# A linear-attention mixture of experts: experts that begin on half blocks, a k and v product in two halves, and a state of 32 columns

**Profiler page.** The page is one execution under the profiler, slowest core; times in us unless marked ns, Lnnn a source line. Parts: engine busy times, 40 slices in busy tenths (PEclk is TensorE's granted clock), DMA queues, the critical chain, the costliest instruction groups (busy, mean ns, idle before and its releaser), DMA issues.

```text
span 1167.6 us, 26189 instructions
## 1 busy us (share of the span) xinstructions
PE 1038.3 (89%) x8982; PEld 761.3 (65%) x8982; DVE 903.1 (77%) x2107; ACT 639.1 (55%) x1575; POOL 510.4 (44%) x477
## 2 busy tenths in 40 slices
PE   6876888799998889999998988979998999899997
PEld 4554566566675567667675766757775777677774
DVE  6884677799985668877798787898888887877764
ACT  2543434455553456666565564746665666555563
POOL 2074144503334441322212226858886554456551
PEclk9988899999998899999999899999999999899998
DMA  9996133323332332222222124331633043214320
GB/s 303 356 383 103 55 119 109 112 73 106 103 108 93 97 93 70 72 71 70 71 70 66 55 70 135 93 102 34 172 102 96 16 141 97 61 52 135 89 83 19
DMA packets 87057, 124.17 MB, mean 106 GB/s; under 512 B 11280, under 2 KB 70160, under 8 KB 82832
## 3 DMA queue, kind: packets, MB, share of 16 engines
q1 hardware_dynamic: 76688, 97.30, 27.9%
q0 software_dynamic: 10240, 25.18, 7.5%
HBM read 71.32 MB, written 51.13 MB: 105 GB/s over the span
## 4 chain that ended last, share of the span: by engine, by line
PE 57%; DVE 22%; ACT 10%; issue 5%; another core or an unknown queue 5%; DMA 0%; POOL 0%; DVEq 0%; SPq 0%; ACTq 0%; POOLq 0%
PE wide L1451 7%; PE bank L1426 7%; PE bank L1511 6%; PE bank L1713 5%; PE wide L1703 5%; PE bank L1703 5%; DVE epp L1789 4%; PE bank L1495 4%; DVE kvw L1796 3%; PE bank L1503 2%; PE bank L1440 2%; PE bank L1413 2%; ACT epp L1764 1%; DVE att L1553 1%
## 5 line engine op out<-in xcount | busy, mean ns | idle before, releaser
L1666 POOL TENSOR_TENSOR kvw<-kvw,hq 128x512 f32<-128x512 f32 x128 | 170.6, 1332 | 150.4 <-ACT kvw L1756 150.0
L261 POOL DMA_INDIRECT routed_rows<-hq,idxs x128 | 130.0, 1016 | 240.0 <-DVE att L1553 105.7
L921 POOL DMA_INDIRECT gst<-attended_rows,idxs x128 | 135.4, 1058 | 211.6 <-DVE att L1553 108.3
L1553 DVE SCALAR_TENSOR_TENSOR att<-reach,endrel,wide 128x1024 f32<-128x1024 f32 x152 | 194.5, 1280 | 40.4 <-PE wide L1451 25.2
L1789 DVE TENSOR_TENSOR epp<-kvw,epp 128x512 fp32r<-128x512 f32 x160 | 144.3, 902 | 77.8 <-ACT epp L1764 75.6
L1713 PE MATMUL bank<-epp,w2p 128*128 128x512 f32 x480 | 162.0, 447 | 9.2 <-DVE epp L1789 9.2
L1764 ACT ACTIVATE epp<-kvw 128x512 fp32r<-128x512 f32 x160 | 100.8, 630 | 94.5 <-DVE kvw L1796 94.4
L1703 PE MATMUL bank<-hp,w1p 128*128 128x512 f32 x480 | 139.0, 398 | 0.0
L1703 PE MATMUL wide<-hp,w3p 128*128 128x512 f32 x480 | 138.1, 397 | 0.0
L1426 PE MATMUL bank<-kvw,turned 128*128 x304 | 131.6, 515 | 3.7 <-ACT turned L1316 1.6
L1451 PE MATMUL wide<-turned,kx 32*128 32x128 f32 x2432 | 114.4, 300 | 18.8 <-DVE att L1553 11.8
(11 more groups left out here) (264 smaller groups left out, 1858.0 us busy)
## 6 DMA issues: line engine op xcount, KB each, us to landing
hq<-weight_rows SPq DMA_DIRECT2D x16, 2048.0 KB
rows<-routed_rows SPq DMA_DIRECT2D x76, 256.0 KB
routed_rows<-zero SPq DMA_DIRECT2D x2, 7168.0 KB
attended_rows<-ob SPq DMA_DIRECT2D x76, 128.0 KB
routed_rows<-zero SPq DMA_DIRECT2D x1, 5120.0 KB, 19.3
out<-fin SPq DMA_DIRECT2D x16, 256.0 KB, 2.4
routed_rows<-hq,idxs POOLq DMA_INDIRECT x128
gst<-attended_rows,idxs POOLq DMA_INDIRECT x128
```

The costliest lines, as they stand in the source:

```text
L261: pool.indirect_dma_start(hs[s], bass.IndirectOffsetOnAxis(idxs[:, t, k:k + 1], 0), hq[:, t, :], None, bounds_check=BLOCKS[s] * P - 1, oob ...
L921: pool.indirect_dma_start(gst[:, u, k, :], None, orow[s], bass.IndirectOffsetOnAxis(idxs[:, t, k % TOPA:k % TOPA + 1], 0), bounds_check=BL ...
L1553: dve.scalar_tensor_tensor(out=att[:, n % 2, :, :], in0=reach[:, :, :].rearrange("p a c -> p (a c)").unsqueeze(1) .to_broadcast([P, 4, 2 * ...
L1666: pool.tensor_tensor(g, g, rows_of(1 - b % 2, n, n + 1), ALU.mult).then_inc(s_eu, 1)
```

**Timings so far.**

| what | value |
|---|---|
| median of 3 runs | 1172.76 us (1167.66 to 1175.07) |
| profiled execution, its own time | 1169.33 us |
| span of the profiled execution | 1167.6 us, mean granted TensorE clock 0.965 |
| busy, share of the span | TensorE 89%, VectorE 77%, ScalarE 55%, GpSimd 44% |
| chain that ended last, by engine | TensorE 57%, VectorE 22%, ScalarE 10% |
| moved by DMA | 124.17 MB, mean 106 GB/s |

**Computes.**

```python
logits = jnp.einsum('bsd,ed->bse', x, gate_w)
rw, sel = jax.lax.top_k(softmax(logits), K)          # E = 8, K = 2
...                                                  # rows sorted by (sequence, expert), at most CAP = 256 of each
q = jnp.einsum('ebtc,kc->ebtk', xe, q_w)
k = jnp.einsum('ebtc,ekc->ebtk', xe, k_w)            # weights of the expert
v = jnp.einsum('ebtc,ekc->ebtk', xe, v_w)
q = (q @ fmq1_w.T) * (q @ fmq2_w.T); k = (k @ fmk1_w.T) * (k @ fmk2_w.T)   # per head
def step(Sst, qkv):                                  # chunks of 64 rows
    attn = jnp.einsum('bihd,bjhd->bhij', qb, kb) * causal
    intra = jnp.einsum('bhij,bjhe->bihe', attn, vb)
    inter = jnp.einsum('bihd,bhde->bihe', qb, Sst)
    Sst = Sst + jnp.einsum('bjhd,bjhe->bhde', kb, vb)
    return (Sst, intra + inter)
```

**Modification.** Every expert of a group now begins on a multiple of 64 rows (GRAIN), which makes 36, 52 and 52 blocks, 140 in all. A block can hold rows of two experts, one in each half. So the k and v product of a block is two products of 64 rows each, to the output partitions 0 to 63 and 64 to 127. The first takes its weights by a register as before; the second takes them from a ring of four buffers, which SyncE fills by one transfer per block (128x384 floats, on chip to on chip, at an address from a register). The state is kept as 128x32: two heads side by side for each group of 32 partitions, made by four products and used by four products per block, and masked by a new small tile `pairm`. Block counts come from a rounding instead of a comparison with a list of steps. The zero tile has 512 columns instead of 1024. The steps among the slots get other numbers.

```diff
-BLOCKS = tuple(-(-(NT * TOPA * n + E - 1) // 4) * 4 for n in SUPER)
+BLOCKS = tuple(-(-(NT * TOPA * n * P + (E - 1) * GRAIN) // (2 * P)) * 2 for n in SUPER)
...
-ZW = 1024
+ZW = 512
...
-        CHOOSE, COUNTS, BASES, SEGMENTS = 1, (8,), 11, 15
-        TABLE = {1: 17, 2: 34}
+        CHOOSE, COUNTS, BASES, SEGMENTS = 15, (22,), 24, 28
+        TABLE = {1: 2, 2: 37}
...
-                chained(dve, dve.tensor_tensor(cn, upto[:, size - 1, :].unsqueeze(2).to_broadcast([P, E, size]),
-                                               steps128[:, 0:size].unsqueeze(1).to_broadcast([P, E, size]), ALU.is_gt))
-                chained(dve, dve.tensor_reduce(nk, cn, AX.X, ALU.add))
+                chained(dve, dve.tensor_scalar(nk, upto[:, size - 1, :], 0.5 * (GRAIN - 1), ROUND, ALU.add, ALU.add))
+                chained(dve, dve.tensor_scalar(nk, nk, -ROUND, None, ALU.add))
...
-        J1 = [C0[1] + 38 + PERIOD * b for b in range(NB)]
+        J1 = [C0[1] + 30 + PERIOD * b for b in range(NB)]
...
+        GATE = 12
+        FIRST_LATE = sum(j - GATE < NBK for j in J1)
...
-        sh = tb("sh", [P, 2, P])
-        kf, km, qm, sm = (hq[:, 4 * i:4 * i + 4, 0:D] for i in range(4))
+        sh = tb("sh", [P, 2, 2 * DK])
+        kf, km, qm = (hq[:, 4 * i:4 * i + 4, 0:D] for i in range(3))
+        sm = hq[:, 12:16, 0:2 * DK]
...
+        def second_of(n):
+            t, cols = (4, slice(D, ROW)) if n < C0[1] else (4 * NT, slice(0, D))
+            return hq[:, t + n % 4 * 3:t + n % 4 * 3 + 3, cols]
...
-                    begin, end = max(C0[s - 1] - 6, 0), C0[s] - 14
+                    begin, end = (C0[s - 1] - 6, C0[s] - 14) if s > 1 else (-2, C0[s] - 12)
...
+            def second_weights(n):
+                if n % 4 == 0:
+                    sp.wait_ge(s_tab, sum(n >= c for c in C0[:NS]))
+                    sp.load(second, expert[GRAIN:GRAIN + 1, n:n + 4])
+                w = sp.snap(second[n % 4], min_val=0, max_val=(E - 1) * KV)
+                if n >= 4:
+                    sp.wait_ge(s_kv, n - 3)
+                sp.dma_start(second_of(n), kvw[:, bass.ds(w, KV)].rearrange("p (a c) -> p a c", c=P)).then_inc(s_wb[n % 4], 16)
...
             for h in range(-3, PAIRS):
                 if 3 <= h + 6 < PAIRS:
                     load(h + 6)
+                for n in (2 * h + 8, 2 * h + 9):
+                    if n < NBK:
+                        second_weights(n)
                 if here(h):
                     store(h)
-                b = at(-18, 2 * h)
+                b = at(-GATE, 2 * h)
...
-                pe.matmul(bank[1][:, 0:KV], turned[:, n // 2 % 3, 0, n % 2, :], kvw[:, bass.ds(w, KV)], start=True,
-                          stop=True).then_inc(s_kv, 1)
+                pe.matmul(bank[1][0:GRAIN, 0:KV], turned[:, n // 2 % 3, 0, n % 2, 0:GRAIN], kvw[:, bass.ds(w, KV)],
+                          start=True, stop=True)
+                pe.wait_ge(s_wb[n % 4], 16 * (n // 4 + 1))
+                pe.matmul(bank[1][GRAIN:P, 0:KV], turned[:, n // 2 % 3, 0, n % 2, GRAIN:P], second_of(n),
+                          start=True, stop=True).then_inc(s_kv, 1)
...
-                pe.matmul(bank[1][:, 3 * P:4 * P], km[:, m % 4, :], vx[:, m % 6, :, 0:DK], start=True,
-                          stop=True).then_inc(s_st, 1)
+                for p in range(4):
+                    mm = pe.matmul(bank[1][32 * p:32 * p + 32, 3 * P:3 * P + 2 * DK],
+                                   km[:, m % 4, 32 * p:32 * p + 32], vx[:, m % 6, 2 * p:2 * p + 2, 0:DK],
+                                   start=True, stop=True)
+                mm.then_inc(s_st, 1)
...
-                pe.matmul(bank[2][:, n % 2 * P:(n % 2 + 1) * P], sm[:, (n + 3) % 4, :], qm[:, n % 4, :],
-                          start=(n % 2 == 0), stop=True, skip_group_check=True)
+                for p in range(4):
+                    r = slice(32 * p, 32 * p + 32)
+                    pe.matmul(bank[2][r, n % 2 * P:(n % 2 + 1) * P], sm[r, (n + 3) % 4, :], qm[r, n % 4, :],
+                              start=(n % 2 == 0), stop=True, skip_group_check=True)
...
-                dve.tensor_tensor(sh[:, m % 2, :], bank[1][:, 3 * P:4 * P], headm[:, :],
-                                  ALU.mult).then_inc(s_sh, 1)
+                dve.tensor_tensor(sh[:, m % 2, :], bank[1][:, 3 * P:3 * P + 2 * DK],
+                                  pairm[:, :, :].rearrange("p a d -> p (a d)"), ALU.mult).then_inc(s_sh, 1)
```

More of the change, by code:

```diff
@@ L28 @@
 KV = 3 * P
+GRAIN = 64
 SUPER = (4, 6, 6)
-BLOCKS = tuple(-(-(NT * TOPA * n + E - 1) // 4) * 4 for n in SUPER)
+BLOCKS = tuple(-(-(NT * TOPA * n * P + (E - 1) * GRAIN) // (2 * P)) * 2 for n in SUPER)
 NS = len(SUPER)
@@ L82, in adaln_block @@
         parity = sb("parity", [P, 2])
+        pairm = sb("pairm", [P, 2, DK])
         reach = sb("reach", [P, 2, P])
@@ L139, in adaln_block @@
         spare = work[:, 2:4, :].rearrange("p a c -> p (a c)")
-        CHUNKS = (2, 4, 4)
-        ROWS = tuple(n // c for n, c in zip(BLOCKS, CHUNKS))
-        assert all(r * c == n and r * b * E <= 1024 for r, c, n, b in zip(ROWS, CHUNKS, BLOCKS, SUPER))
+        CHUNKS = (2, 3, 3)
+        ROWS = tuple(-(-n // c) for n, c in zip(BLOCKS, CHUNKS))
+        assert all(r * b * E <= 1024 for r, b in zip(ROWS, SUPER))
         tiny = choice[:, :, :, :].rearrange("p a t e -> p (a t e)")
@@ L146, in adaln_block @@
         nblk, base = (tiny[:, 544 + 32 * i:544 + 32 * i + NS * E].rearrange("p (s e) -> p s e", e=E) for i in range(2))
-        steps128 = tiny[:, 608:608 + NT * max(SUPER)]
         before = wq[:, :, :, :].rearrange("p b e i -> p (b e i)")[:, 0:E * E].rearrange("p (e f) -> p e f", e=E)
@@ L187, in chosen @@
             return selb_late[:, NT * (B0[s0] - B0[2]):NT * (B0[s1] - B0[2]), :]
-        MASKS = 17 + 2 * NS
+        MASKS = 16 + 2 * NS
         IDENT, HEADM, NW1 = 2, 5, 6 + 6 + 10
@@ L196, in adaln_block @@
         COUNT = 5
-        CHOOSE, COUNTS, BASES, SEGMENTS = 1, (8,), 11, 15
-        TABLE = {1: 17, 2: 34}
+        CHOOSE, COUNTS, BASES, SEGMENTS = 15, (22,), 24, 28
+        TABLE = {1: 2, 2: 37}
+        ROUND = float(GRAIN * 2 ** 23)
         FOLD = (2, 3, 4, 7, 8, 9, 10, 11)
         HIGH, LOWS = 6, 8
-        EXPONENT, WEIGHTS = 50, 52
-        LINEAR = 60
+        EXPONENT, WEIGHTS = 23, 30
+        LINEAR = 52
         s_x = [sem(f"x_loaded{i}") for i in range(5)]
@@ L336, in bases @@
             size = NT * SUPER[s]
-            cn = spare[:, 0:E * size].rearrange("p (e t) -> p e t", e=E)
             sf = spare[:, 0:E * E].rearrange("p (e f) -> p e f", e=E)
@@ L346, in bases @@
                 chained(dve, dve.tensor_reduce(ba, sf, AX.X, ALU.add))
-                chained(dve, dve.tensor_scalar(ba, ba, float(P), None, ALU.mult))
                 chained(dve, dve.tensor_tensor(pos, pos, ba.unsqueeze(1).to_broadcast([P, size, E]), ALU.add))
@@ L380, in table @@
                 chunk, step = divmod(part, 3)
-                rows_ = slice(C0[s] + chunk * nr, C0[s] + (chunk + 1) * nr)
+                nr = min(nr, nk - chunk * nr)
+                rows_ = slice(C0[s] + chunk * ROWS[s], C0[s] + chunk * ROWS[s] + nr)
                 within = spare[:, 0:nr * nb * E].rearrange("p (k c) -> p k c", k=nr)
@@ L398, in table @@
                 wx = spare[:, 0:nk * (E - 1)].rearrange("p (k e) -> p k e", k=nk)
-                chained(dve, dve.tensor_tensor(wx, first[:, cs].unsqueeze(2).to_broadcast([P, nk, E - 1]),
+                chained(dve, dve.tensor_tensor(wx, slot[:, cs].unsqueeze(2).to_broadcast([P, nk, E - 1]),
                                                base[:, s, 1:E].unsqueeze(1).to_broadcast([P, nk, E - 1]), ALU.is_ge))
@@ L563, in routing_gpsimd @@
                                allow_small_or_imprecise_dtypes=True))
-            link(pool.iota(steps128[:, :], [[P, NT * max(SUPER)]], base=0, channel_multiplier=0,
-                           allow_small_or_imprecise_dtypes=True))
             link(pool.memset(before[:, :, :], 1.0))
@@ L817, in routing_vector @@
                                                AX.X, ALU.add))
+                    link(dve.tensor_copy(pairm[:, :, :], parity[:, :].unsqueeze(2).to_broadcast([P, 2, DK])))
                 elif i == COUNT + 3:
@@ L875, in adaln_block @@
         PERIOD, GATHER, CHAIN, ROUTE = 10, 18, 10, 33
-        J1 = [C0[1] + 38 + PERIOD * b for b in range(NB)]
-        assert all(J1[B0[s]] - GATHER >= C0[s + 1] + 3 for s in range(NS))
+        J1 = [C0[1] + 30 + PERIOD * b for b in range(NB)]
+        assert all(J1[B0[s]] - GATHER >= C0[s + 1] for s in range(NS))
         SPREAD = 21
-        FIRST_LATE = sum(j - 18 < NBK for j in J1)
+        GATE = 12
+        FIRST_LATE = sum(j - GATE < NBK for j in J1)
         def at(step, slot, batches=NB):
@@ L902, in load_gate @@
                 sp.wait_ge(s_ws, 1)
+                sp.wait_ge(s_tab, NS)
             sp.dma_start(gate_row(b), gr[b].unsqueeze(0).to_broadcast([P, D])).then_inc(s_gl[b % 2], 16)
@@ L1240, in adaln_block @@
```

(16 more changed lines are left out.)

**Estimate beforehand.** The prediction took TensorE to be the limit in the attention stage. It summed -40 us for removed slots, +7 for the halves and -4 for zeroing and VectorE waits to -37 us: 1136 us, range 1112 to 1174.

**Effect.** The edit cost 1.3% of the run time.

The changed kernel took 1186.31 us (median of 10, 1176.86 to 1191.25) against 1171.34 us (median of 10, 1164.16 to 1175.78) for the kernel before: ratio 1.0129, 95% interval 1.0095 to 1.0162, slower. Its profiled execution, 1198.05 us, is its slowest, 12 us above the median, so sizes read from its trace are somewhat large; what is said of causes rests on the runs of the experiments.

A forecast was written before the change was run, and what follows sets the result against it.

The forecast's parts named there:

- 12 early slots of 3.0 to 3.7 us go, about -40 us: Attention stage: 12 of 152 slots, early ones, are removed while the later jobs keep their places counted from its end; about -40 us.
- The halves overlap nearly fully, +7 us: k and v product: its two halves use different column groups and overlap nearly fully; 0.05 us a slot allowed, +7 us.
- The rival price, two halves one after the other and 1224 us: k and v product: halves run one after the other, +91 us against -40, near 1224 us; slower by over 1% given 0.14.
- The state's and carry's eight records each cost what the two cost today: State and carry products in the attention stage: each becomes 8 small records costing about 0.29 us, as much as today.
- The second weights land in time: Second weights' transfers: 196 KB a slot, about 60 GB/s, issued about four slots ahead, should land in time.
- -4 us for fewer rows to zero and shorter VectorE waits: Term of the sum: fewer rows to zero and shorter waits of VectorE save 4 us.

The follow-up runs named there:

- run 39: No run label: 39 counts slots in the changed kernel with one k and v product and the state of 128 columns; 1156.79 us, 0.9862 of the kernel before.

**Why the prediction was wrong.**

The prediction was 1136 us; the change made the kernel 1.3% slower, about 15 us. The main cause: GpSimd's issues of indirect transfers hold up TensorE's products, and the change put the same issues into fewer slots and made the k and v, the state and the carry products of each slot (the carry product adds what the running state gives to the outputs) into smaller ones, which wait longer beside them. With the indirect transfers left out, the kernel before fell from 1168.05 to 1101.86 us (66 us, ratio 0.9436), and the changed kernel from 1.0129 to 0.9184 of the kernel before (some 110 us, to 1074.43 us); without them the change gains 27 us, with them it loses 15.

- "12 early slots of 3.0 to 3.7 us go, about -40 us" is the first of three steps that failed. With the blocks and step numbers alone changed and all products as before (the second expert's weights left out), the kernel gained 1.4% (1156.79 us), about 16 us: 20 us in the stage (547 against 567 us), of which the experts stage behind it took some 6 back. The price of a slot was not the mistake, since one without an issue took 3.16 us in the kernel before, and 12 of these are 38 us. What the step put at nothing is that the issues of the stage, some 170, stay and move closer together. In that run 39 of 139 slots had two or more of them, against 33 of 151 before, and these slots took 203 us instead of 172.
- "The halves overlap nearly fully, +7 us" is the second. It was right where nothing is issued: 0.79 us for both against 0.65, and a slot of 3.02 us against 3.01. The rival price, two halves one after the other and 1224 us, did not come. Under the issues it was mis-sized: with the second weights' transfers left out, one product again instead of the halves brought the kernel from 1.0107 to 0.9957 of the kernel before, 1.5%, about 17 us.
- "The state's and carry's eight records each cost what the two cost today" is the third: right in the slot without an issue (0.18 us for the state against 0.32, and 0.35 for the carry against 0.37), and wrong under the issues. With the state of 128 columns put back beside the one product the kernel fell from 0.9957 to 0.9862, 1.0%, about 12 us. Put back alone, with the halves in place, it brought no clear gain (1180.81 us, ratio 1.0108), so the split between halves and state holds for this order of the steps.
- "The second weights land in time" was not contradicted. With all 140 transfers left out the kernel took 1179.86 us, 1.0107 of the kernel before against 1.0129 with them, and the intervals overlap.
- "-4 us for fewer rows to zero and shorter VectorE waits" did not show: the first scores start at 134.7 us, before at 135.1.
- A part that the prediction left out: the experts stage became longer. The first to the last of its 160 hidden products, by VectorE's line, before and in the changed kernel:

```profile
L1796 DVE TENSOR_TENSOR kvw<-wide,kvw x160: 675/682/692, 709.9 to 1152.9; 128x512 f32<-128x512 f32 x160
```

```profile
L1833 DVE TENSOR_TENSOR kvw<-wide,kvw x160: 675/682/692, 729.9 to 1180.8; 128x512 f32<-128x512 f32 x160
```

  443.0 us became 450.9, and it was 448.7 us with the blocks alone and 447.6 against 438.6 us in the pair without indirect transfers. It goes with the 140 blocks or the new step numbers; which, was not tried.

In sum, -16 us for the blocks, +17 for the halves and +12 for the state make +13 of the measured +15 us, where the prediction had -40, +7 and 0.

How a burst grows can be read from the trace. In a burst of four gathers (indirect transfers for the later jobs, issued one behind the other) the kernel before got attend, the product of the masked scores with v, through after the second issue and then ran the 128-wide k and v product and the turns during the third and fourth; the copy behind attend started 2.9 us after the first issue's start. In the changed kernel it started 6.0 us after it, behind the fourth. TensorE had records for 3.56 and 1.75 us of 5.10 us.

After such a wait the granted clock fell to 0.50, its 1.2 GHz level, for several us: it averaged 0.92 over the changed kernel's stage, 0.98 over the one before, and 1.00 in both without indirect transfers. The Trainium skill, TensorE: Matmul & The Clock Gate, section What's actually happening, says "the default state is throttled, and activity releases the throttle"; this trace agrees, with 0.50 after TensorE had records in 1.75 of 6.00 us and 1.00 in a later stretch where it had them in 12.76 of 13.00. The lower clock comes with the waits here, since the stage without issues does not have it, but it adds to them: by the clock's records it stood at 0.50 for 89 us of the changed kernel's profiled stage, for 28 us of the one before and for 31 us with the blocks and step numbers alone. If all of that time was TensorE's at half speed, the difference is worth up to some 30 us, an upper estimate. How much of the halves' and the state's cost is the wait itself and how much the lower clock behind it, no run separates.

What stays open is why the products wait. That they do is shown by leaving out the issues, and that the smaller ones wait longer by putting back the k and v product and the state; that it is their size, and not their number or another thing in which they differ, is inferred.

**What to carry to other kernels.**

When a change removes steps, ask what other work moves into those that stay: here a slot took 3.2, 3.4, 4.3 or 6.1 us by the number of GpSimd's indirect transfers issued in it, and taking 12 slots away gained half of what they had cost, since the transfers stayed. A product that is as fast alone can be slower beside another engine, so an estimate of a change to products should look at the stretches in which that engine is busy. Leaving out the suspected work in both kernels, before and changed, tells in one pair of runs whether a lost gain lies in the change itself or in what it meets.

**What the runs showed of the hardware that was not expected.**

GpSimd's indirect transfers held up TensorE. The updates of the semaphores that the products raise tell when each ended. From the last end of scores before it to the end of attend it took, in the attention stage, by what lay between (an issue counts for 1.0 us; its packets, those of GpSimd's DMA queue, began 1.6 to 1.8 us after its start where it stood alone):

```
median us, slots              before     changed
neither issue nor packets     0.57, 60   0.57, 63
an issue, no packets          0.89, 44   1.00, 16
packets, no issue             0.41, 20   0.18, 40
```

So attend is late with an issue and not with the packets that follow. The largest effect is with several issues in a row, as in the bursts above. GpSimd's own arithmetic did not do this: of 15 attends beside its products and no issue, in both traces, 11 took the 0.57 us; the others took 0.16, 0.16, 1.01 and 2.05, and 2.05 is also the longest in both runs without the indirect transfers.

The state's product comes right behind attend, as one product of 128 columns or as four of 32. It ended more than 1 us after attend in so many slots:

```
one of 128 columns:
  kernel before                                            0 of 151
  changed kernel, this state put back                      0 of 139
  changed kernel, this state and one k and v product       1 of 139
  kernel before without the indirect transfers             0 of 151
four of 32 columns:
  changed kernel                                           9 of 139
  changed kernel without the second weights' transfers     9 of 139
  changed kernel with one k and v product                 10 of 139
  changed kernel without the indirect transfers            0 of 139
```

With the issues the four small products are thus late where the one wide product is not, in kernels that differ in little else. The Trainium skill, SBUF — State Buffer, section Who interferes with whom, says of the ports that "PE and ACT never wait on anyone". Whether a port is what TensorE waits for, no run here shows; but that GpSimd's work leaves TensorE alone does not hold in this kernel, by 66 us before the change and some 110 us after it.
